# Graph layer 2 with the node rows put through W2 before they are summed over edges, and the residual kept on chip

**Profile.** One profiled execution on the slowest core, in us unless ns is written; L12 is line 12 of the kernel. 1 busy time (PEld: TensorE's weight loads), 2 busy tenths in 40 slices (PEclk: granted clock), 3 DMA queues, 4 the chain that ended last, 5 costly groups with the idle time before them and its releaser, 6 DMA issues.

```text
span 642.2 us, 11889 instructions
## 1 busy us (share of the span) xinstructions
PE 528.0 (82%) x2988; PEld 368.3 (57%) x2988; DVE 406.9 (63%) x1693; ACT 317.4 (49%) x796; POOL 432.5 (67%) x448
## 2 busy tenths in 40 slices
PE   1389889897978889799889988899899899899520
PEld 0267666664856656577656766556677566556310
DVE  5597666666666667766667767577777687523331
ACT  1376555555655555655536655455665455411000
POOL 6377777777777777777777777777777777200442
PEclk9999999999556559755579655599755899899755
DMA  8433232322332323333333323232333323101221
GB/s 265 88 74 84 76 94 71 91 75 76 85 91 71 85 77 87 81 89 84 82 80 85 96 72 85 77 85 77 93 86 85 82 81 92 29 5 41 64 65 39
DMA packets 81024, 52.12 MB, mean 81 GB/s; under 512 B 53836, under 2 KB 73911, under 8 KB 80823
## 3 DMA queue, kind: packets, MB, share of 16 engines
q0 software_dynamic: 13312, 27.29, 15.2%
q1 hardware_dynamic: 67639, 24.01, 15.0%
HBM read 37.78 MB, written 3.24 MB: 64 GB/s over the span
## 4 chain that ended last, share of the span: by engine, by line
POOL 49%; PE 19%; issue 18%; DMA 5%; DVE 4%; SPq 2%; ACT 1%; DVEq 0%; ACTq 0%; POOLq 0%
POOL work L725 48%; PE ps L806 8%; PE ps L942 3%; PE ps L774 3%; PE ps L789 2%; DMA out<-work 2%; POOL work L1079 1%; DMA work<-residual_rows 1%; ACT AT L917 1%; PE ps L529 1%; DMA work<-in_x,idx 1%; DVE work L865 1%; DMA bases<-in_first 1%; SPq L719 1%; PE ps L549 1%
## 5 line engine op out<-in xcount | busy, mean ns | idle before, releaser
L725 POOL DMA_INDIRECT work<-in_x,idx x416 | 412.0, 990 | 137.0 <-issue 125.3
L917 ACT CAST AT<-ps 128x350 f32 x416 | 196.6, 473 | 97.5 <-PE ps L792 60.3
L789 PE MATMUL ps<-work 128*128 128x350 f16 x416 | 159.0, 422 | 30.0 <-DVE work L865 13.4
L774 PE MATMUL ps<-work 128*128 128x39 f32 x832 | 168.9, 369 | 0.0
L774 PEld LDWEIGHTS ps<-work 128*128 128x128 f32 x832 | 160.4, 286 | 11.7
L865 DVE TENSOR_SCALAR work<-work 128x350 f16<-128x350 f16 x416 | 115.2, 325 | 37.1 <-PE ps L789 31.4
L894 DVE TENSOR_TENSOR work<-ps,work 128x512 f32<-128x512 f32 x104 | 71.4, 687 | 93.1 <-DMA work<-in_x,idx 92.7
L789 PEld LDWEIGHTS ps<-work 128*128 128x128 f16 x416 | 60.9, 146 | 87.3 <-ACT AT L917 39.9
L792 PE MATMUL ps<-work 128*128 128x25 f16 x416 | 94.5, 228 | 0.0
L925 ACT ACTIVATE work<-work 128x512 f32<-128x512 f32 x104 | 65.5, 630 | 47.5 <-DVE work L894 45.7
L855 DVE TENSOR_SCALAR work<-work 128x128 f16<-128x128 f16 x416 | 77.7, 262 | 4.9 <-issue 4.9
(11 more groups left out here) (121 smaller groups left out, 430.2 us busy)
## 6 DMA issues: line engine op xcount, KB each, us to landing
work<-work SPq DMA_DIRECT2D x312, 32.0 KB
work<-in_x,idx POOLq DMA_INDIRECT x416
work<-in_efT SPq DMA_DIRECT2D x52, 64.0 KB
hT<-in_xT SPq DMA_DIRECT2D x1, 1600.0 KB, 9.8
xb<-in_x SPq DMA_DIRECT2D x25, 64.0 KB, 2.2
residual_rows<-xb SPq DMA_DIRECT2D x25, 64.0 KB
work<-residual_rows SPq DMA_DIRECT2D x6, 250.0 KB
out<-work SPq DMA_DIRECT2D x6, 250.0 KB
```

Of the source, the lines that this page charges most:

```text
L725: pool.indirect_dma_start(gath[:, u % BUFS, j, :], None, x, bass.IndirectOffsetOnAxis(idx[:, t:t + 1], 0))\
L774: mm = nc.tensor.matmul(psP, gath[:, v % BUFS, j, :], od[:, v % 2, j, :], start=(j == 0), stop=(j == GROUP - 1))
L789: nc.tensor.matmul(psA[j % 2], own[j], mv[:, j, :], start=True, stop=False, skip_group_check=True).then_inc(mv_used, 1)
L917: nc.scalar.copy(AT[:, :, bass.ds(base[j], CWIN)], psA[j % 2].rearrange("p (a w) -> p a w", w=CWIN)).then_inc(copied, 1)
```

**Timings so far.**

| | us |
|---|---|
| median of three runs | 641.23 |
| profiled execution | 644.02 |
| its span | 642.2 |
| TensorE busy in the span | 528.0 |
| VectorE, ScalarE busy | 406.9, 317.4 |
| GpSimd busy, 412.0 of it in 416 gathers | 432.5 |
| TensorE busy in 480 to 540 | 57.12 of 60 |
| TensorE busy in 565 to 600 | 35.00 of 35 |
| TensorE busy in 600 to 642 | 6.67 of 42 |

**Task.**

```python
# layer 1
e = (edge_feat @ We1 + be1) @ We2 + be2
msg = relu(e + x[src])
pooled = segment_sum(msg, dst)
h = (1.0 + eps) * x + pooled
h = bn(relu(bn(h @ Wm1 + bm1)) @ Wm2 + bm2)
x1 = layernorm(x + h)
# layer 2
aggr = segment_sum(x1[src], dst)
out = layernorm(x1 + (x1 @ W1.T + b1) + aggr @ W2.T + b2)
```

**Patch.** Layer 2 is computed in the other order: x1 goes through W1 and W2 at once in the node step (y = x1 W2), the three bf16 parts are those of y, and the sum over edges takes a 128 x 128 block of counts as the stationary operand and a part of y (128 columns) as the moving one, so its result has one row for each node. Rows of the residual stay in SBUF, in the place of h, and take the sums as they are evicted, all by VectorE. A planner in Python hands out pairs (destination block, source block), up to 30 products in a group; what is left runs behind the loop, the pairs with the last source block at the very end. The node step begins one group sooner and takes three groups in place of five. Gathers use eight slots up to group 39 and four from there. The outputs lose the product with W2 and the read-back, and ScalarE does the last pass in place of GpSimd; each chunk has a buffer of its own.

```diff
-NODE_SLOT = [last_group(q) + 2 for q in range(BLOCKS)]
-READY = 5
+NODE_SLOT = [last_group(q) + 1 for q in range(BLOCKS)]
+READY = 3
...
+FILL = 30
+LEAST = 12
+def plan():
+    left = {(d, b) for d in range(BLOCKS) for b in range(BLOCKS)}
+    sums, fill = [], [[] for _ in range(GROUPS)]
+    now, todo = None, []
+    for u in range(GROUPS):
+        room = FILL
+        while room >= PARTS:
+            if not todo:
+                if len(sums) >= 2 and u < sums[-2].end_slot + 2:
+                    break
+                there = {c: sorted((d, b) for d, b in left if d in zones(c)
+                                   and max(NODE_SLOT[d], NODE_SLOT[b]) + READY <= u) for c in range(CHUNKS)}
+                c = max(there, key=lambda c: len(there[c]))
+                if len(there[c]) < LEAST:
+                    break
+                now, todo = Sum(len(sums), c, there[c]), list(there[c])
+                sums.append(now)
+                left -= set(todo)
+            pair = todo.pop(0)
+            fill[u].append((now, pair))
+            room -= PARTS
+            if not todo:
+                now.end(now.pairs, u)
+    if todo:
+        now.end(now.pairs[:-len(todo)], GROUPS - 1)
+    return sums, fill, left | set(todo)
+SUMS, FILLERS, LEFT = plan()
...
+OWN = 4
+def homes():
+    found, taken = [], set()
+    for q in range(BLOCKS):
+        if q < OWN:
+            found.append(None)
+            continue
+        for c, b in itertools.product(range(CHUNKS - 1), range(BLOCKS)):
+            if (b, c) in taken or any((d, b) in LEFT for d in zones(c)):
+                continue
+            last = max(s.index for s in SUMS if s.chunk == c and any(x == b for _, x in s.pairs))
+            if SUMS[last].end_slot < NODE_SLOT[q] + 2:
+                taken.add((b, c))
+                found.append((b, c, last + 1))
+                break
+        else:
+            raise ValueError(q)
+    return found
+HOMES = homes()
+RING = 2 * BUFS
+FAR_COLUMN = 2560
+FAR = FAR_COLUMN // (GROUP * CWIN) - 1
+RING_END = (FAR - 2) // RING * RING
+def home_of_group(u):
+    return u % RING if u < RING_END else u % BUFS
+def group_ahead(u):
+    ahead = [v for v in range(max(0, u - RING), u) if home_of_group(v) == home_of_group(u)]
+    return ahead[-1] if ahead else None
...
+        def y_part(q, k):
+            if HOMES[q] is None:
+                return xp[:, q, k * D:(k + 1) * D]
+            b, c, _ = HOMES[q]
+            return AT_bf[:, b, c * BANK + k * D:c * BANK + (k + 1) * D]
+        def rows_of(d0, d1):
+            return hT[:, d0 * BLOCK:d1 * BLOCK]
...
+        FAR_BLOCK = 11
+        def gathered_rows(u):
+            h = home_of_group(u)
+            if h < BUFS:
+                return gath[:, h, :, :].rearrange("p (b j) d -> p b (j d)", b=2)
+            b = FAR_BLOCK + 2 * (h - BUFS)
+            return AT_32[:, b:b + 2, FAR_COLUMN // 2:FAR_COLUMN // 2 + 2 * D]
+        def gathered_tile(u, j):
+            return gathered_rows(u)[:, j // 2, j % 2 * D:(j % 2 + 1) * D]
...
+        def node_out1(pe, q, parts=True):
+            _, psY = node_banks(q)
+            pe.wait_ge(x1T_done, q + 1)
+            if q:
+                pe.wait_ge(res_done, q)
+                if parts:
+                    pe.wait_ge(rest_done, q)
+            nc.tensor.matmul(psY[:, D:3 * D], x1T[:, :], w12T, start=True, stop=False)
+            nc.tensor.matmul(psY[:, D:2 * D], brow[:, 2, :], brow[:, 1, :], start=False, stop=True).then_inc(o1_done, 1)
+        def node_res(dve, q):
+            _, psY = node_banks(q)
+            dve.wait_ge(o1_done, q + 1)
+            nc.vector.tensor_tensor(rows_of(q, q + 1), x1s[:, q % 2, :], psY[:, D:2 * D], ALU.add).then_inc(res_done, 1)
         def node_hi(act, q):
-            act.wait_ge(x1_done, q + 1)
-            if home_free(q):
-                act.wait_ge(sum_mm, home_free(q))
-            nc.scalar.copy(x1p(q, 0), x1s[:, q % 2, :]).then_inc(hi_done, 1)
+            _, psY = node_banks(q)
+            act.wait_ge(o1_done, q + 1)
+            if HOMES[q]:
+                act.wait_ge(sum_mm, HOMES[q][2])
+            nc.scalar.copy(y_part(q, 0), psY[:, 2 * D:3 * D]).then_inc(hi_done, 1)
...
-        def node_store(sp, q):
-            sp.wait_ge(res_done, q + 1)
-            sp.dma_start(res_dram[q * BLOCK:(q + 1) * BLOCK, :], xb[:, q % XB, :]).then_inc(res_stored[q % XB], 16)
...
+            for u in range(RING, GROUPS):
+                pool.wait_ge(p_done, group_ahead(u) + 1)
                 gather(pool, u)
+        def products(to, d, b, first, last):
+            m = block_rows(d)
+            z = d % ZONES * D
+            for k in range(PARTS):
+                mm = nc.tensor.matmul(to[0:m, z:z + D], AT[:, b, d * BLOCK:d * BLOCK + m], y_part(b, k),
+                                      start=first and k == 0, stop=last and k == PARTS - 1)
+            return mm
...
+                for s, (d, b) in FILLERS[u]:
+                    if (d, b) == s.pairs[0]:
+                        if s.turn:
+                            pe.wait_ge(evicted[s.bank], s.turn)
+                        pe.wait_ge(copied, GROUP * (last_group(s.d1 - 1) + 1))
+                        pe.wait_ge(lo_done, max(x for _, x in s.pairs) + 1)
+                    mm = products(psG[s.bank], d, b, (d, b) == s.pairs[0], (d, b) == s.pairs[-1])
+                    if (d, b) == s.pairs[-1]:
...
+        def evict(dve, u):
             for s in EVICT.get(u, []):
-                if s.before is None:
-                    continue
-                n0, n1 = CHUNKS[s.chunk]
                 dve.wait_ge(sum_mm, s.index + 1)
-                dve.wait_ge(evicted[s.before.bank], s.before.turn + 1)
-                nc.vector.tensor_tensor(hT[:, n0:n1], hT[:, n0:n1], psG[s.bank][:, 0:n1 - n0], ALU.add)\
+                z0, z1 = s.d0 % ZONES * D, s.d0 % ZONES * D + (s.d1 - s.d0) * D
+                nc.vector.tensor_tensor(rows_of(s.d0, s.d1), rows_of(s.d0, s.d1), psG[s.bank][:, z0:z1], ALU.add)\
...
         def late_pe(pe):
-            work_left = [(c, b) for c in LATE_CHUNKS for b in range(LATE_FROM)]
-            share = -(-len(work_left) // len(LATE_SLOTS))
+            soon = [(d, b) for c in (5, 6, 0, 1) for b in range(LAST) for d in zones(c) if (d, b) in LEFT and b < LAST - 1]
+            later = [(d, b) for c in (0, 1, 2, 3, 4, 5, 6) for d in zones(c) for b in range(LAST)
+                     if (d, b) in LEFT and (d, b) not in soon]
+            opened = set()
...
+            pe.wait_ge(lo_done, LAST)
+            add_pairs(later)
+            pe.wait_ge(lo_done, BLOCKS)
+            for c in range(CHUNKS):
+                add_pairs([(d, LAST) for d in zones(c)]).then_inc(acc_done, 1)
...
+        def output_front(dve, c):
+            m, k = part(c)
+            r, w = rows_of(zones(c)[0], zones(c)[-1] + 1), c % 2
             dve.wait_ge(acc_done, c + 1)
-            if c >= 2:
-                dve.wait_ge(o_done, c - 1)
-            nc.vector.tensor_tensor(aggT[c % 2][:, 0:n1 - n0], acc(c), hT[:, n0:n1], ALU.add).then_inc(agg_sum, 1)
-        def agg_of(c):
-            return (agg_sum, c + 1) if c < EARLY_UNITS else (agg_copy, c - EARLY_UNITS + 1)
-        def agg_of_general(c):
-            return agg_copy, c + 1
-        def output_pe(pe, c, of):
-            n0, n1 = CHUNKS[c]
-            from_sem, count = of(c)
-            pe.wait_ge(from_sem, count)
-            if c >= 2:
-                pe.wait_ge(f_sb, c - 1)
-            for b in range((n1 - n0) // OROWS):
-                mm = nc.tensor.matmul(psO[c % 2][0:OROWS, b * D:(b + 1) * D],
-                                      aggT[c % 2][:, b * OROWS:(b + 1) * OROWS], w2T, start=True, stop=True)
-            mm.then_inc(o_done, 1)
-        def output_load(sp, c):
-            n0, n1 = CHUNKS[c]
-            if c >= 2:
-                sp.wait_ge(fin_done, c - 1)
-            ends = -(-n1 // BLOCK)
-            for k in range(XB):
-                sp.wait_ge(res_stored[k], 16 * len(range(k, ends, XB)))
-            sp.dma_start(res[c % 2][0:OROWS, 0:(n1 - n0) // OROWS, :], res_dram[n0:n1, :]
-                         .rearrange("(k p) d -> p k d", p=OROWS)).then_inc(res_in[c % 2], 16)
-        def output_store(sp, c):
-            n0, n1 = CHUNKS[c]
-            m, k = OROWS, (n1 - n0) // OROWS
-            sp.wait_ge(fin_done, c + 1)
-            sp.dma_start(out[n0:n1, :].rearrange("(k p) d -> p k d", p=m), fin[c % 2][0:m, 0:k, :])\
-                .then_inc(stored[c % 2], 16)
-        def output_dve(dve, c):
-            n0, n1 = CHUNKS[c]
-            m, k = OROWS, (n1 - n0) // OROWS
-            r, w = res[c % 2], c % 2
-            dve.wait_ge(o_done, c + 1)
-            dve.wait_ge(res_in[c % 2], 16 * (c // 2 + 1))
-            nc.vector.tensor_tensor(r[0:m, 0:k, :], r[0:m, 0:k, :],
-                                    psO[c % 2][0:m, 0:k * D].rearrange("p (k d) -> p k d", d=D), ALU.add)\
-                .then_inc(f_sb, 1)
```

(201 more changed lines are left out.)

220 lines of the change are left out of this document (82 added, 138 removed).

**Estimate beforehand.** GpSimd's gathers were taken to bound the loop, then TensorE's late products and an output chain waiting for residual reads. Sum: 641 - 9 + 3 - 22 - 10 = 603 us, range 588 to 620.

**Outcome.** The edit saved 6.5% of the run time.

The changed kernel took 600.4 us in the median (599.84 to 604.27), the kernel before 641.45 us beside it: a ratio of 0.9355, interval 0.9308 to 0.9401. In a second series of runs, on another chip, it was 596.91 against 637.84 us, a ratio of 0.935 (0.9305 to 0.9395). The profiled execution has a span of 598.1 us where 642.2 stood.

A forecast was written before the change was run, and what follows sets the result against it.

The forecast's parts named there:

- 6 net: Loop: gathers end about 9 us sooner with the eight-slot ring, less perhaps 3 us lost near the end.
- the late products: TensorE behind the loop: about 500 products left, 30 us against 55, so minus 20 to 25; 22 in the sum.
- the tail: Outputs lose read-back, fp32 products and GpSimd's pass; perhaps 25 us behind the last product against 42, stores crowding, so minus 10.
- The ring: GpSimd's gathers: eight slots close the 9.33 us hole ahead of the 17th; gathers end about 9 us sooner, at about 542.
- The loop with many small products: TensorE in the loop: some 1,400 products, 84 to 150 us against 60 before; most fits within GpSimd's 5.1 us a group.
- a product cost of 0.25 us: Rival: weight switches don't overlap, TensorE bounds the loop, time near 665 us; any slower outcome was given 0.03.
- four feature products: TensorE: four products of 128 columns take 0.38 us, 0.60 in slower stretches, so about 0.06 and 0.11 us each.
- 450 to 470: Planner: estimated block pairs, of 625, done in the loop.
- About 3 us were to be lost near the end: Loop: most added products fit in TensorE's turns, with perhaps 3 us lost near the end.

**Why the prediction came out right, and which of its terms were off.**

The time, 600.4 us, lies close to the 603 us forecast, in part by luck. In the traces the loop ended 14.8 us sooner where 6 net were forecast, the late products gave 6.6 where 22 were, the tail 22.6 where 10 were: errors in opposite directions, which cancelled.

**The main cause.** Two parts of the change give most of the 41 us, and neither is the turned-round product. The first is that the outputs no longer wait for residual rows read back through two buffers. With these rows read ahead and a buffer for each chunk, and nothing else altered, the kernel before took 617.7 us in place of 635.85, 18.2 us less. The second is the gather ring. With the eight-slot gather ring alone it took 624.4 in place of 637.84, 13.4 us less. The two ratios multiplied, 0.9717 x 0.9764, are 0.949; the changed kernel stands at 0.935, so about 9 us are left for all the rest, if the parts add up. These 9 us weren't split by a run. The traces place 6.6 of them between the loop and the outputs: 36.8 us from the last message product to the last large product of chunk 5 in the kernel with the reads ahead (557.24 to 594.06), 30.2 us in the changed one; 2.0 more lie in the tail, 20.8 against 18.8 us.

**The ring: right in kind, its size uncertain.** The forecast was that GpSimd's row of gathers sets the loop and that closing its hole of 9.33 us gives 9 us. The run with the ring alone gave 13.4 us (at least 11.7), and four slots put back into the changed kernel cost 10 to 16. In traces with equal gather time the ring alone ended the last message product 8.5 us sooner (548.77 against 557.24), which is the hole; the surplus in the times isn't explained. In the changed kernel with four slots, in its quickest execution, the last gather ended 5.6 us later but the last message product only 2.1 later, so there part of the hole was made up. Of the 12.2 us by which the last gather ended sooner after the change (538.7 against 550.9), not all is the ring's: the 416 gathers were busy for 405.0 us after and 412.0 before, but 405.4 us also in the kernel with only the reads ahead, so gathers vary by 7 us without any change in the loop. The Trainium skill (SBUF — State Buffer, Who interferes with whom) has VectorE in a two-port mode and GpSimd block each other at a shared pair of ports; single gathers of 0.94 us here took up to 1.36 us, but no run tied that to an operation of VectorE.

**The loop with many small products: right, small loss in another place.** Feared was a product cost of 0.25 us if weight loads didn't overlap. 267 products in a row took 15.60 us, 0.058 us each, at a granted clock of 1.00; 15 at a granted clock of 0.50 took 1.81 us, 0.12 each. Both are as forecast from four feature products. The Trainium skill (TensorE: Matmul & The Clock Gate, Back-to-back issue gap) gives about 81 ns for each sustained pair of weight load and 128-column product; here the trace disagrees, 58 ns. The planner put 476 of 625 pairs into the loop, just above the forecast of 450 to 470. About 3 us were to be lost near the end; the trace shows 6.5 us of waits on GpSimd instead, most of them in the middle of the loop.

**The late products: the first term that failed.** Forecast was 30 us against 55, so 20 to 25 us less. From the last message product to the last large one the traces have 36.8 us before and 30.2 after, 6.6 less; the kernel with the reads ahead has 36.8 too. The 55 us came from counting 255 late products of 500 columns, since a group of the page lists 270 in the loop. Another group holds 60 more, whose stationary operand comes from another tile. So 330 ran in the loop and 195 behind it, and 75 of these have only 125 columns: 120 x 0.22 + 75 x 0.06 = 31 us, not 55. After the change 149 pairs, 447 products, cost 447 x 0.058 = 26 us. Moreover the place of a product hardly matters near the end: with 25 pairs more behind the loop, the loop's last message product ended 4.4 us sooner and the last product at the same time.

**The tail: the second term that failed.** Forecast was 10 us less, since all stores now come together. It fell from 41.4 to 18.8 us, by 22.6. The waits for reads had been seen, but only two of them (8.21 and 6.92 us); there are five, 23.5 us in all, and too little was booked for them. Each read was issued only when GpSimd's pass, two chunks earlier, had freed its buffer. With all reads ahead these waits fell to 0.3 us and the tail to 20.8. Waits for a store to free a buffer went with the same edit, but none of them came last in the kernel before. Part of the 22.6 isn't the change's: from the end of the last store's issue to the end of the kernel there were 8.6 us before and 5.2 after, but 5.2 also in the kernel before with the ring alone, whose outputs are the same. The crowding of stores costs little: six stores of 256 KB and a small one follow VectorE's beat of 2.18 us a chunk. The product with W2, kept in the kernel with the reads ahead, is worth 2 us at most, the distance of the two tails. The engine of the last pass was no part of it: on GpSimd again, the pass left the tail at 18.8 us.

**What to carry to other kernels.**

When a stage near the end runs at the beat of round trips through two buffers, count its transfers and their full latency (here 5.5 to 7.9 us each, against 2 to 3 us of passes a chunk); in the kernel before, issuing all reads ahead into memory that is free by then gave 18 us by itself. If one engine issues without pause from start to end, a single early hole in its row can be lost time for the whole kernel, though its busy share is only 67%. And before a count is multiplied by a duration, add up all groups of that source line: the same instruction is listed apart when an operand lives in another tile.

**What the runs showed of the hardware that was not expected.**

- GpSimd's normalising pass over 125 x 128 fp32 values took 0.79 us, the one over 128 x 128 took 0.45 us. They differ in rows, in operations (subtract and multiply, multiply and add) and in where the scalars lie; which of these counts wasn't tried.
- Transfers of 125 rows ran slower than those of 128 rows. In the kernel with the reads ahead transfers of 125 rows ran without a pause at a share of 0.36. In the changed one the stores of 128 rows are issued 2.18 us apart and move in bursts of about a microsecond, with pauses between them; over 590 to 594 us that averages to 132 GB/s, which is the beat of the issues and no limit of the transfers. The second stretch is one burst; the microsecond before it has a share of 0.18, the one behind it 0.09 (columns: stretch, its length, busy time of the five engines, granted clock, share of the 16 DMA engines, GB/s).

```profile
606.00:610.00 4.00, 0.00 (x0) 0.00 (x0) 0.00 (x0) 0.00 (x0) 0.12 (x1) 0.50 0.36 109
```

```profile
593.00:594.00 1.00, 0.00 (x0) 0.00 (x0) 0.00 (x0) 0.00 (x0) 0.00 (x0) 0.50 0.89 255
```

The Trainium skill (DMA: Bandwidth & Descriptors, Why a DMA increments its semaphore by 16 and not by 1) says that a transfer uses the largest number of engines up to 16 that divides its outer dimension, which makes 5 for 125 rows and 16 for 128. The trace agrees in the main: the share of 0.36 is 5.8 engines of 16, that of 0.89 is 14. Row count alone wasn't varied.

- From the end of the last store's issue to the end of the kernel there were 5.2 us in some executions and 8.5 to 8.6 in others, with the same output code: 8.6 in the kernel before, 5.2 in it with the ring alone, 5.2 in the changed kernel, 8.5 in it with four slots. No trace says why.

- Of two kernels whose loops are the same, one had gathers of 990 ns and the other of 974 ns in the mean, 7 us over the run: a difference of that size between two traces needs a run of its own before it is put down to a change.
